# Sort batches dealt five in four units, and products of ones and zeros in TensorE's waits

### What does this kernel compute?

```python
x = x + segment_sum(vals[:, None] * (layernorm(x) @ weight.T)[col], row)   # row=src, col=dst, 32768 edges
y = layernorm(x)
scores = softmax(y @ Wg + bg);  top2 = top_k(scores, 2), scaled to sum 1
h = gelu(einsum('td,edf->etf', y, W1) + b1)          # 8 experts, 512 -> 64
x = x + einsum('te,etd->td', combine(top2), einsum('etf,efd->etd', h, W2) + b2)
```

### What does the change do?

The deal of HOT and TWO batches to units goes from six in five units to five in four, so that the batches finished after each of the first 13 units change from 1, 2, 3, 5, 6, 7, 8, 9, 11, 12, 13, 14, 15 to 1, 2, 3, 5, 6, 7, 8, 10, 11, 12, 13, 15, 15. Besides, TensorE issues products of the ones tile and the zeros tile (128 x 512) into the bank SHARE, whose content nobody reads: 4 before node 0, 10 before the first messages of the second sweep, 4 and 8 before the transposes of y in p = 1 and 2, and 6 before the gate of p = 1.

```diff
 def batches_in(u):
     def done(v):
-        return len(SIZES[ONE]) + min((v * 6 + 1) // 5, len(BATCH) - len(SIZES[ONE]))
+        return len(SIZES[ONE]) + min(v * 5 // 4, len(BATCH) - len(SIZES[ONE]))
     return range(done(u), done(u + 1))
...
+            def keep_going(n):
+
+                for _ in range(n):
+                    nc.tensor.matmul(bank[SHARE][:, :], ones[:, :], zeros[:, :], start=True, stop=True)
+
             def node(i):
                 if i + 1 < NB:
                     transpose_node(i + 1)
+                if i == 0:
+                    keep_going(4)
                 pe.wait_ge(xnT_split, i + 1)
...
                 if p < NB:
                     hot_messages(n)
+                    if p == 0:
+                        keep_going(10)
                     messages(n, 0, first=False)
                 if 2 <= p < NB + 1:
                     transpose_shares(d, h)
+                if 1 <= p < 3:
+                    keep_going(4 * p)
                 if 1 <= p < NB + 1:
                     pe.wait_ge(y_made, b + 1)
...
                 if p < NB:
                     messages(n, 1, first=False)
+                if p == 1:
+                    keep_going(6)
                 if 1 <= p < NB + 1:
                     pe.wait_ge(yT_split, b + 1)
```

### What did one profiled run look like?

How to read it: one execution, slowest core, us unless ns; L and a number is a source line. 1 busy time by engine, 2 the same in 40 slices (tenths; PEclk the granted TensorE clock), 3 DMA queues, 4 the chain that set the end, 5 groups by cost and what they waited for, 6 DMA issues and landing times.

```text
span 396.9 us, 7693 instructions
## 1 busy us (share of the span) xinstructions
PE 361.1 (91%) x2714; PEld 234.1 (59%) x2714; DVE 318.7 (80%) x847; ACT 261.4 (66%) x613; POOL 262.4 (66%) x311
## 2 busy tenths in 40 slices
PE   4969988899999899999946599999999999999975
PEld 4646544465556566666613467756766676777752
DVE  5799763966687779995956789989999999999862
ACT  4787818123111686799686878877888888888640
POOL 4845437777777777774777777777777777774000
PEclk9999989899999999999969989999999999999999
DMA  7901117777777866767966667777777777776001
GB/s 226 348 5 54 53 53 220 230 246 236 247 229 211 235 209 192 210 193 204 312 205 187 173 190 206 208 208 227 222 228 220 226 225 219 222 224 185 29 28 53
DMA packets 32454, 75.42 MB, mean 190 GB/s; under 512 B 10888, under 2 KB 10888, under 8 KB 32416
## 3 DMA queue, kind: packets, MB, share of 16 engines
q0 software_dynamic: 17920, 58.73, 50.3%
q1 hardware_dynamic: 14496, 16.20, 11.9%
HBM read 66.53 MB, written 8.39 MB: 189 GB/s over the span
## 4 chain that ended last, share of the span: by engine, by line
PE 62%; DVE 11%; POOL 10%; ACT 8%; issue 5%; DMA 4%; SPq 0%; ACTq 0%; DVEq 0%
PE bank L1028 27%; PE bank L1142 18%; POOL rows L461 10%; PE bank L1099 8%; DMA rows<-h_dram,at_i 3%; ACT ratio_rows L562 2%; PE bank L1198 2%; DVE sort_tiles L783 2%; PE bank L1062 1%; ACT ratio_rows L551 1%; PE bank L1228 1%; PE bank L1036 1%; PE bank L1212 1%; PE bank L1073 1%; PE bank L1158 1%
## 5 line engine op out<-in xcount | busy, mean ns | idle before, releaser
L461 POOL DMA_INDIRECT rows<-h_dram,at_i x224 | 235.2, 1050 | 76.9 <-issue 66.4
L1142 PE MATMUL bank<-rows,wsel 128*128 128x512 f16 x448 | 121.2, 389 | 7.0 <-DVE rows L847 7.0
L551 ACT ACTIVATE ratio_rows<-rows,ratio 128x512 f16<-128x512 f16 x128 | 81.8, 717 | 8.9 <-DMA rows<-h_dram,at_i 8.9
L1142 PEld LDWEIGHTS bank<-rows,wsel 128*128 128x128 f16 x448 | 59.8, 137 | 44.4 <-issue 12.2
L1028 PE MATMUL bank<-wgT,xnT 128*128 128x512 f16 x192 | 47.0, 397 | 1.3 <-DVE xnT L752 1.3
L847 DVE TENSOR_TENSOR rows<-rows,ratio_rows 128x2048 f16<-128x2048 f16 x32 | 39.0, 1219 | 9.5 <-ACT ratio_rows L551 9.3
L1099 PE MATMUL bank<-sort_tiles 128*128 128x192 f16 (+1 forms) x256 | 44.9, 341 | 1.1 <-DVE sort_tiles L783 1.1
L1028 PE MATMUL bank<-xnT,w1s 128*128 128x128 f16 x768 | 45.4, 219 | 0.0
L1028 PE MATMUL bank<-w2s,sharedT 128*128 128x512 f16 x192 | 44.1, 379 | 1.1 <-DVE result L944 0.9
L1028 PEld LDWEIGHTS bank<-xnT,w1s 128*128 128x128 f16 x768 | 43.0, 98 | 0.0
L1099 PEld LDWEIGHTS bank<-sort_tiles 128*128 128x128 f16 x256 | 29.1, 116 | 13.6 <-DVE sort_tiles L783 1.9
(11 more groups left out here) (170 smaller groups left out, 538.2 us busy)
## 6 DMA issues: line engine op xcount, KB each, us to landing
out_dram<-result SPq DMA_DIRECT2D x16, 256.0 KB
rows<-h_dram,at_i POOLq DMA_INDIRECT x224, 4.0
acc<-in_x_dram SPq DMA_DIRECT2D x3, 1024.0 KB, 10.5
h_dram<-result SPq DMA_DIRECT2D x8, 256.0 KB, 4.1
h_dram<-sharedT SPq DMA_DIRECT2D x7, 256.0 KB, 3.9
acc<-in_x_dram SPq DMA_DIRECT2D x2, 512.0 KB, 4.5
wg_in<-in_L_gnn_weight_dram SPq DMA_DIRECT2D x1, 1024.0 KB, 8.8
sort_tiles<-in_L_ffn_W_dram SPq DMA_DIRECT2D x4, 256.0 KB, 5.8
```

The source lines that it names most:

```text
L461: g.indirect_dma_start(row_tile(n, t), None, h_dram[0:EARLY * P if c == ONE else N, :], bass.IndirectOffsetOnAxis(ap=at_i[c][:, b, t:t + 1 ...
L551: last = nc.scalar.activation(ratio_rows[:, k % 2, t, :], row_tile(n, sub * TI + t)[:, 0:D], ACT.Copy, scale=ratio[c][:, b, sub * TI + t:s ...
L1142: last = nc.tensor.matmul(out_ap, left, right, start=(first and t == 0 and i == 0), stop=(t == m - 1 and i == len(terms) - 1))
```

### How long did it take before?

| what | before |
|---|---|
| median of 3 runs | 401.23 us (400.97 to 401.38) |
| profiled execution, its own time | 398.68 us |
| its span in the trace | 396.9 us |
| TensorE matmul busy | 361.1 us (91%) |
| VectorE busy | 318.7 us (80%) |
| ScalarE busy | 261.4 us (66%) |
| GpSimd busy | 262.4 us (66%) |
| indirect loads, from one end to the next start when nothing is waited for | 0.30 us |
| TensorE clock granted, 190 to 200 us, 200 to 210 us | 1.00, 0.66 |
| same, 220 to 230 us, 230 to 240 us | 0.96, 0.87 |
| same, 20 to 30 us | 1.00 |
| chain that ended last, share of PE, DVE, POOL, ACT | 62%, 11%, 10%, 8% |

### What did the forecast say?

From 170 to 260 us GpSimd's indirect row loads were taken to bind, up to the landing starting at 254.82 us, then TensorE. 401.23 - 3.45 (gap at the seam) - 0.2 (products) = 397.6 us, range 395.8 to 399.6 us.

### What happened to the run time?

| | before | after |
|---|---|---|
| median | 401.14 us (9 runs, 400.11 to 403.57) | 397.15 us (9 runs, 396.30 to 399.70) |
| profiled execution, its span | 398.68 us, 396.9 us | 398.68 us, 396.9 us |

What follows compares the result with a forecast made beforehand.

Steps and rivals of the forecast that it cites:

- Dealt five in four ... 3.45 us off the chain: Seam of the sweeps: last sort batch in unit 11, not 12, shrinks the first TWO load's wait from 3.75 to 0.30 us.
- its rival: VectorE's extra batch in units 7 and 11 delays hot steps, first sweep ends 5 us later: about 402.5 us; chance of slower 0.05.
- I count 0.2 us: Idle products in TensorE's waits lift the clock, saving 2.2 us of TensorE time, mostly turned into waiting for rows: 0.2 us gained.
- so it should cost nothing: ScalarE's last hot steps and TensorE's first sweep end about 1 us later, inside the 5.41 us wait before block 16: no cost.
- stand at a full clock already: The four products before node 0 find TensorE's clock already full, so they gain 0.

### Why was the prediction right in its sum and wrong in two terms?

**What made the kernel faster.** The main cause is the gap in GpSimd's row loads at the seam of the two sweeps. In the kernel before, the first load of the second sweep waited 3.75 us for ScalarE's copy of the sorted indices; with the last sort batch one unit earlier the copy is done before it is asked for, and the load follows after 0.30 us. The 3.44 us were taken out in each of the six traces with that batch moved and in neither of the two without. With this batch alone moved, the kernel took 397.59 us against 401.65 us, a gain of 3.8 us (interval 2.5 to 5.1). The prediction's 3.45 us for it was right in mechanism and size. The move also lets the load of the expert weights start earlier (183.81 us before, 180.63 us after), and whether a part of the gain comes from that is not settled.

**The step that failed: "Dealt five in four ... 3.45 us off the chain", taken as the worth of the whole deal.** The deal alone, without any product, gained 2.0 us (0.8 to 3.2), not 3.45 us. It also puts two sort batches into unit 7 of the first sweep, 4.35 us of TensorE where one took 2.25 us. Before, the second of them came one unit later. The row loads wait for the sums behind them: load 72, counted from 0, waited 1.42 us in the kernel after and 1.00 us with the deal alone, and with only the last batch moved no more than the usual 0.30 us. Loads 0 to 95, those of the first sweep, took 127.9 to 128.2 us in three of four traces with two batches there and 126.7 to 127.3 us in the four with one. The prediction looked for the cost of the deal in VectorE's and ScalarE's hot steps. It named units 7 and 11 only in its rival, in which they delay those steps; it did not name a wait of the loads for TensorE. The difference in time between the deal alone (0.9951) and the last batch alone (0.9905) points the same way as the waits, but the two intervals overlap, and a second pair (0.9889 with, 0.9853 without the batch in unit 7, both with the products) overlaps too. The waits are shown; that they are the whole difference is not.

**The other mis-sized term: "I count 0.2 us" for the products of ones and zeros.** They gained 1.7 us with the old deal (0.6 to 2.8). On top of the moved batch the middle values say about as much (0.9853 of the time before with both, 0.9905 with the batch alone), but these come from two chips and their intervals touch. The argument was that TensorE's saving ends in a wait for the next rows. The trace of after does show such a wait: the second sweep's first block took 2.36 us less, and the wait behind it grew from 1.55 to 2.73 us, so about half went there, not nearly all. And the term was read from one execution of before that was a lucky one: it took 398.68 us where the median is 401.2 us, with a mean granted clock of 0.978, while the 35 later runs of the same kernel have a median of 0.970. At 1.2 and 2.4 GHz a mean of 0.970 is 6% of the span at the lower level, 24 us; 0.978 is 4.4%, some 17 us. The kernel with the products alone has 0.979. So in the trace that the term was sized from, the clock was by chance already as high over the whole span as with the products, though it was low at the start of the second sweep, as the prediction says. That the clock is how the products pay is argued, not shown. Among the 35 runs of before the clock and the time hardly go together; among the 11 on the other chip the two with the highest clocks, 0.979 and 0.983, were the two fastest, at 399.13 and 398.97 us. No single trace shows the 1.7 us in one place.

The Trainium skill, "TensorE: Matmul & The Clock Gate", HAM oscillation — how this bites in real kernels, says that a matrix engine left idle long enough by waits falls back to half clock and starts the next work cold. The traces agree: the 16 products of the second sweep's first block took 6.01 us after an idle of 5.41 us in before and 3.65 us after the filler products in after.

**The later end of the first sweep, "so it should cost nothing",** held. The prediction let it fall into the 5.41 us for which TensorE waits before the second sweep's first block. With the deal alone the copy of the indices came in time and TensorE still waited 3.0 us there, so the first sweep's end had room.

**The four products before node 0 (the first block of h that TensorE makes, at about 24 us)** were counted as 0 because they "stand at a full clock already". That was read from the same lucky execution. In two of the four traces without filler products the granted clock at 20 to 30 us was 0.66, and node 0's 12 products took 4.78 and 5.21 us instead of 2.76 us; in all four traces with them it was 1.00. The four took 1.03 us, and TensorE still waited 0.4 us behind them. Counted from the start of node 0's transposes, the first row load came 35.3 and 35.5 us later in the two slow traces, 34.7 to 34.8 us later in five with the full clock, and 33.1 us later in the trace of before. So 0.6 to 0.8 us of the products' 1.7 us may come from here in executions that would have had the slow clock; that is an estimate from these traces, and no run took the four alone.

**In short:** 3.45 + 0.2 us was forecast. Measured were 4.0 us by the medians and 3.5 us by the ratio, and 2.0 + 1.7 us for the two parts alone. The deal brought about as much less than its term as the products brought more. The total was right by luck, with two errors that cancel.

### What carries over to other kernels?

When one engine issues nearly without a break for two thirds of the span, look for the few places where it waits for something else, and at what stands in front of that something in the program order of the engine that makes it; here one sort batch, one unit earlier, was worth 3.8 us. A change of a whole schedule rule moves more than the item that matters: move that item alone, and see whether the rest of the rule costs. And before a term is sized from a trace, compare the profiled execution's own time and clock with those of the timed runs; here a lucky trace hid a stretch of slow clock at 20 to 30 us that two other traces show.

### What did the runs show of the hardware?

A row load on GpSimd takes 0.95 us undisturbed, and longer where it starts while VectorE is working between two tiles of on-chip memory. In before, a fold (VectorE adds what ScalarE has scaled to the rows, in place) and a load:

```profile
235.69 1.22 DVE L847 TENSOR_TENSOR rows<-rows,ratio_rows 128x2048 f16<-128x2048 f16 x1
```

```profile
235.85 1.87 POOL L461 DMA_INDIRECT rows<-h_dram,at_i  x1 [0.30 <-issue]
```

The load began 0.16 us after the fold and ended 0.81 us after it, nearly its own 0.95 us later, as if it had stood still meanwhile. All 16 loads of before that start after 205 us while a fold is running show it: they take 1.01 to 1.87 us, which is 0.95 us plus the rest of the fold, less 0.13 us. Where the load starts first and the fold begins during it, 13 of 23 kept their 0.95 us and the others took 1.20 to 1.44 us. In the later blocks 8 loads take 10.7 us with such stretches, and not 8 x 1.25 = 10.0 us. The Trainium skill, "SBUF — State Buffer", SBUF: two separate sides, describes the port pair that the two engines share as an exclusive lock: whoever starts first holds it for the whole instruction, VectorE among others with an operation on two inputs in on-chip memory, against a GpSimd operation that reads that memory. The fold has two such inputs and the load reads its indices `at_i`, and the rows above agree; no run here took the folds away to test it.

Executions of one and the same kernel spread widely here: 397.85 to 403.70 us over 35 runs of before. In the eight traces the first row load starts anywhere from 56.41 to 59.54 us.
